# One block for the whole program, the first output projection inside the first attention

**Trace summary.** One profiled execution on the slowest core, in us unless ns is written; L12 is line 12 of the kernel. 1 busy time (PEld: TensorE's weight loads), 2 busy tenths in 40 slices (PEclk: granted clock), 3 DMA queues, 4 the chain that ended last, 5 costly groups with the idle time before them and its releaser, 6 DMA issues.

```text
span 425.8 us, 5362 instructions; the slowest of 8 cores (418.6 to 425.8 us)
## 1 busy us (share of the span) xinstructions
PE 368.9 (87%) x1859; PEld 257.7 (61%) x1859; DVE 260.2 (61%) x477; ACT 211.4 (50%) x365; POOL 180.4 (42%) x256
## 2 busy tenths in 40 slices
PE   1699989999999887599999999998799999996562
PEld 1576653333333225487878789776688888885351
DVE  4548997788888713517567554545755767556322
ACT  1532244777777684033334232574766786666010
POOL 3480059853554600105151510071668766675300
PEclk9999995999999898879999999999999999998956
DMA  8955340443311102700300205413044234520000
GB/s 213 322 120 102 61 75 3 76 77 72 59 24 43 62 2 46 275 2 0 100 0 0 100 1 199 139 53 146 0 197 175 105 125 190 199 99 0 0 2 25
DMA packets 13738, 37.08 MB, mean 87 GB/s; under 512 B 3036, under 2 KB 3180, under 8 KB 11408
## 3 DMA queue, kind: packets, MB, share of 16 engines
q1 hardware_dynamic: 13424, 36.35, 28.4%
q10 hardware_dynamic: 288, 0.39, 0.5%
HBM read 30.05 MB, written 0.26 MB: 71 GB/s over the span
## 4 chain that ended last, share of the span: by engine, by line
PE 26%; DVE 16%; ACT 10%; issue 5%; DMA 2%; POOL 2%; POOLq 0%; SPq 0%; DVEq 0%
PE psum L222 13%; PE psum L1075 5%; PE psum L1061 3%; ACT psum L1671 3%; DVE m_up L1740 3%; ACT qk L1637 3%; DMA x_res<-in_x 2%; DVE m_down L1740 2%; DVE statsC L1186 2%; DVE psum L1755 1%; DVE l_negmax L1758 1%; POOL rstdC L989 1%; PE psum L1547 1%; ACT m_gate L1677 1%; DVE ternary L1198 1%
## 5 line engine op out<-in xcount | busy, mean ns | idle before, releaser
L746 DVE TENSOR_REDUCE negmax<-psum 128x2 f32<-128x1024 f32 x64 | 75.6, 1218 | 15.7 <-PE psum L544 15.1
L1464 POOL TENSOR_TENSOR spare<-ctx,spare 128x2048 fp32r<-128x2048 f32 x7 | 32.3, 4617 | 24.3 <-ACT spare L1665 24.3
L1464 POOL TENSOR_TENSOR qk<-ternary,qk 128x2048 fp32r<-128x2048 f32 x8 | 36.8, 4603 | 11.8 <-ACT qk L1637 11.8
L989 POOL TENSOR_TENSOR rstdC<-vepsC,neghalf 128x1 f32<-128x1 f32 x16 | 8.8, 551 | 77.3 <-DVE vepsC L1194 77.3
L853 ACT ACTIVATE x_res<-psum 128x512 f32<-128x512 f32 (+1 forms) x56 | 34.2, 663 | 13.7 <-PE psum L563 13.0
L853 ACT ACTIVATE wkv_raw<-psum 128x512 f32<-128x512 f32 (+1 forms) x58 | 33.8, 635 | 11.1 <-PE psum L563 10.9
L222 PE MATMUL psum<-spare,m_down 128*128 128x512 f32 x132 | 34.7, 415 | 2.6 <-DVE m_down L1740 2.6
L1740 DVE TENSOR_TENSOR m_up<-psum,m_gate 128x512 fp32r<-128x512 f32 (+1 forms) x32 | 18.4, 618 | 27.9 <-ACT m_gate L1677 20.4
L222 PEld LDWEIGHTS psum<-spare,m_down 128*128 128x128 f32 x132 | 25.3, 197 | 10.7 <-DVE m_down L1740 4.5
L1740 DVE TENSOR_TENSOR m_down<-psum,m_down 128x512 fp32r<-128x512 f32 (+1 forms) x24 | 16.5, 690 | 18.8 <-ACT m_down L1655 13.7
L1075 PE MATMUL psum<-m_down,qk 128*128 128x512 f32 x96 | 24.3, 401 | 0.0
(11 more groups left out here) (241 smaller groups left out, 945.4 us busy)
## 6 DMA issues: line engine op xcount, KB each, us to landing
ternary<-in_wq SPq DMA_DIRECT2D x7, 1024.0 KB, 6.8
ctx<-in_wo SPq DMA_DIRECT2D x7, 1024.0 KB, 4.9
m_up<-qk SPq DMA_DIRECT2D x30, 64.0 KB, 2.3
spare<-qk SPq DMA_DIRECT2D x24, 64.0 KB, 2.4
v<-in_x SPq DMA_DIRECT2D x2, 512.0 KB, 5.3
ctx<-in_qkvw SPq DMA_DIRECT2D x1, 1024.0 KB, 8.9
wkv_raw<-in_qkvw SPq DMA_DIRECT2D x1, 1024.0 KB, 12.6
x_res<-in_qkvw SPq DMA_DIRECT2D x1, 1024.0 KB, 16.8
```

The source lines that it names most:

```text
L746: dve.tensor_reduce(negmax[t % 2][:, q, 2 * pair:2 * pair + 2], psum[:, 2 * pair:2 * pair + 2, :], AX_X, ALU.max, negate=True).then_inc(ma ...
L989: pool.tensor_tensor(rstd[:, n, :], veps[:, n, :], neghalf[:, :], ALU.pow).then_inc(rstd_ok[n], 1)
L1464: pool.tensor_tensor(flat(lo), flat(raw), flat(hi).bitcast(F32), ALU.subtract).then_inc(sem, 1)
```

**Starting point.**

- time, median of 2 runs: 431.31 us (430.26 to 432.37)
- the profiled execution's own time: 427.86 us
- its span on the slowest core: 425.8 us (cores: 418.6 to 425.8)
- PE busy: 368.9 us (87%)
- VectorE (DVE) busy: 260.2 us (61%)
- ScalarE (ACT) busy: 211.4 us (50%)
- GpSimd (POOL) busy: 180.4 us (42%)
- PE in the chain that ended last: 26%

**Reference program.**

```python
def _L0_attn_ref(x, attn_qkvw, attn_qkvb, attn_ow, attn_ob):   # x: (2, 512, 512), 32 heads of 16
    qkv = (x @ attn_qkvw + attn_qkvb).reshape(B, S, 3, HEADS, hd)
    ...
    scores = jnp.einsum('bhqd,bhkd->bhqk', q, k) * scale
    probs = jax.nn.softmax(scores, axis=-1)
    ctx = jnp.einsum('bhqk,bhkd->bhqd', probs, v)
    ctx = jnp.transpose(ctx, (0, 2, 1, 3)).reshape(B, S, H)
    return ctx @ attn_ow + attn_ob
...
x = x + _layernorm(_L0_attn_ref(_layernorm(x), ...))   # first attention
x = x + _layernorm(_L0_ffn_ref(_layernorm(x), ...))    # gate, up and down: ternary octonion matrices
x = x + _layernorm(_L1_attn_ref(_layernorm(x), ...))   # second attention, causal, 32 heads of 128
x = x + _layernorm(_L1_ffn_ref(_layernorm(x), ...))    # linear layer with routed low-rank part
```

**Change tried.** One block holds the whole program; the later stages use the semaphores of the first with an offset, and small tiles are shared. The output projection moves into the first attention: two turns of heads make one chunk of 128 columns of ctx0, which is transposed in bank 7 and split into wkv_hi and wkv_lo. Three chunks of the projections of token tiles 0 and 1 stand ahead of the last two weightings, those of tiles 2 and 3 around the last chunk's transposes, and the last chunk of all four at the end. Matmuls on a tile of ones (keep_busy) run ahead of and between the first transposes. The values' weights are loaded ahead of the gate, up and down weights; the values' bias is added once per token tile; x_res is loaded in two parts behind the last weighting, and ob earlier. The diff, cut to its core:

```diff
+OUT_BANK = (4, 5, 0, 1)
...
             with nc.Block() as block:
                 @block.sync
                 def _(sp):
+                    front.sync(sp)
                     mid.sync(sp)
                     last.sync(sp)
...
+    def chunk_at(n):
+        return (n - NB - C_TURN_LAG - 1) // (2 * NB) if n > NB + C_TURN_LAG and (n - NB - C_TURN_LAG - 1) % (2 * NB) == 0 else None
...
         sp.dma_start(raw[1], w_v[:, :, D:2 * D]).then_inc(w_in[1], 16)
+        sp.dma_start(raw[2], w_v[:, :, 2 * D:3 * D]).then_inc(w_in[2], 16)
         sp.dma_start(gate, a["gateT"]).then_inc(tern_in, 16)
...
-            sp.dma_start(raw[2], w_v[:, :, 2 * D:3 * D]).then_inc(w_in[2], 16)
...
+        pool.wait_ge(bias_v_in, 16)
+        for t in range(NT):
+            pool.wait_ge(v_rows_ok, t + 1)
+            pool.tensor_tensor(v0[:, t, :], v0[:, t, :], v_bias[:, :], ALU.add).then_inc(v_biased, 1)
...
+        def turn_maxima(t):
+            pe.wait_ge(msplit_ok, t + 1)
+            if t in (4, 6):
+                pe.wait_ge(chunk_lo_ok, t // 2 - 1)
...
+        def keep_busy(times):
+            for _ in range(times):
+                mm = pe.matmul(bank[7], fresh[0][:, K_SIDE, 0:P], fresh[0][:, K_SIDE, :], start=True, stop=True)
+            return mm
+
+        def turn_chunk(c):
+            pe.wait_ge(normed, 2 * c + 2)
+            for q in range(QT):
+                mm = pe.transpose(bank[7][:, q * P:(q + 1) * P], ctx0[:, q, c * P:(c + 1) * P], ident[:, :])
+            mm.then_inc(bridge.c_turned, 1)
+
+        def project_out(t, chunks):
+            pe.wait_ge(chunk_lo_ok, max(chunks) + 1)
+            if 0 in chunks:
+                pe.wait_ge(ow_lo_ok, KC)
+                pe.wait_ge(exped, ALONE * G + (24 if t < 2 else 26))
+            toks = slice(t * P, (t + 1) * P)
+            mm = three(pe, bank[OUT_BANK[t]], [(wkv_hi[:, c, toks], wkv_lo[:, c, toks], ow_hi[:, c, :], ow_lo[:, c, :])
+                                               for c in chunks], start=(0 in chunks), stop=(KC - 1 in chunks))
+            if KC - 1 in chunks:
+                mm.then_inc(bridge.o_done, 1)
+
+        pe.wait_ge(ones_ok, 1)
+        keep_busy(10)
         pe.wait_ge(ident_ok, 1)
         for t in range(QT):
...
+            if t == 1:
+                keep_busy(5)
+        keep_busy(7).then_inc(busy_done, 1)
...
+            if n == BLOCKS + BEHIND - 1:
+                project_out(0, range(KC - 1))
+            elif n == BLOCKS + BEHIND:
+                project_out(1, range(KC - 1))
             if weigh is not None and n >= BLOCKS:
                 context(weigh)
             t = turn_after(n, C_TURN_LAG)
             if t is not None:
                 turn_context(t)
+            if chunk_at(n) is not None:
+                turn_chunk(chunk_at(n))
         turn_context(T - 1)
+        project_out(2, range(KC - 1))
+        turn_chunk(KC - 1)
+        project_out(3, range(KC - 1))
+        for t in range(NT):
+            project_out(t, range(KC - 1, KC))
...
+        def chunk_low(c):
+            dve.wait_ge(chunk_hi_ok, c + 1)
+            dve.tensor_tensor(wkv_lo[:, c, :], bank[7], wkv_hi[:, c, :].bitcast(F32), ALU.subtract).then_inc(chunk_lo_ok, 1)
...
+        def chunk_high(c):
+            act.wait_ge(bridge.c_turned, c + 1)
+            act.activation(wkv_hi[:, c, :], bank[7], ACT.Copy).then_inc(chunk_hi_ok, 1)
...
     def sync(sp):
-        sp.dma_start(ob[:, :], a["ob"].rearrange("(a n) -> a n", a=1).to_broadcast([P, D])).then_inc(x_in, 16)
-        sp.dma_start(x_res[:, :, :], a["x"].rearrange("(t p) h -> p t h", p=P)).then_inc(x_in, 16)
+        sp.wait_ge(bridge.weighted, 6 * NT)
+        sp.dma_start(ob[:, :], a["ob"].rearrange("(a n) -> a n", a=1).to_broadcast([P, D])).then_inc(ob_in, 16)
+        sp.wait_ge(bridge.weighted, 8 * NT)
+        sp.dma_start(x_res[:, 0:1, :], x_v[:, 0:1, :]).then_inc(x_in0, 16)
+        sp.dma_start(x_res[:, 1:NT, :], x_v[:, 1:NT, :]).then_inc(x_in1, 16)
...
         def before():
-            for t in range(NT):
-                turn(ctx0[:, t, :], bank[C_BANK + t], c_turned)
-            for t in range(NT - 1):
-                project(t)
             turn_x1(0)
-            project(NT - 1)
-            pe.wait_ge(y_ok, NT - 1)
+            pe.wait_ge(bridge.built, BUILDS)
```

More of the change, by code:

```diff
@@ L92, with at @@
 OCT = octonion_table()
+OUT_BANK = (4, 5, 0, 1)
+@dataclass
+class Since:
+    sem: object
+    base: int
+    def at(self, n):
+        return self.sem, self.base + n
+@dataclass
+class Over:
+    x_normed: Since
+    x_turned: Since
+    x_high: Since
+    x_low: Since
+    stat: Since
+    aggr: Since
+    eps: Since
+    rstd: Since
+    weights_in: list
+    x_in: list
+    bias_in: Since
+    value_bias_in: Since
+    weights_high: Since
+    q_low: Since
+    k_low: Since
+    v_low: Since
+    bias_scaled: Since
+    projected: Since
+    out_high: Since
+    out_low: Since
+    values_done: Since
+    value_rows: Since
+    biased: Since
+    busy: Since
+    cleared: Since
+    ternary_in: Since
+    summed: Since
+    totalled: Since
+    means: Since
+    down_mean: Since
+    limits: Since
+    scales: Since
+    above: Since
+    minus: Since
+    zeroed: Since
+    ident: Since
 @dataclass
@@ L157, in program @@
         ident = sb(whole, "ident", [P, P])
-        neghalf = sb(whole, "neghalf", [P, 1])
+        halves = sb(whole, "neghalf", [P, NT])
+        neghalf = halves[:, 0:1]
+        norm = (sb(whole, "ln_stats", [P, 4, 6]), sb(whole, "ln_mv", [P, 4, 2]), sb(whole, "ln_eps", [P, 4]),
+                sb(whole, "ln_rstd", [P, 4]))
+        small = [sb(whole, f"small{i}", [P, 4, 4]) for i in range(3)]
         xT_hi = sb(whole, "xT_hi", [P, KC, TOK], F32R)
@@ L178, in program @@
         with ExitStack() as tmp:
[L179 to L182, removed]
+            y2, ob = rows
             tT_hi = sb(tmp, "tT_hi", [P, KC, P], F32R)
@@ L185, in program @@
             bridge = Bridge(*sems(tmp, "M_wkv_lo M_wq0_lo M_wv_lo M_wk_in M_h_lo M_d_done M_y2 M_x2_turned M_x_turned M_xT_lo "
[L186 to L190, removed]
+                                       "M_early_done M_built M_weighted M_c_turned M_o_done"))
+            front, over = heads_and_attention0(nc, tmp, sb, sems, psum, bank, a, ident, halves, norm, small, xT_hi, xT_lo, x_res, wkv, qk,
+                                         v0, ctx0, tern[:, ABOVE_AT:], scales, parts, signs, mats, ow_hi, ow_lo, spare, rows,
+                                         bridge)
+            mid = middle(nc, tmp, sb, sems, bank, a, ident, neghalf, norm, x_res, ctx0, xT_hi, xT_lo, tern, scales, wkv,
+                         qk, v0, mats, spare, ob, tT_hi, tT_lo, y2, bridge)
+            last = layer1(nc, tmp, sb, sems, psum, bank, a, ident, neghalf, norm, small, xT_hi, xT_lo, x_res, wkv, tern, ctx0,
+                          m_gate, m_up, m_down, qk, spare, ob, tT_hi, tT_lo, y2, bridge, over, out)
             with nc.Block() as block:
@@ L248, in load_head, with heads_and_attention0 @@
                      ).then_inc(sem, 16)
-def heads_and_attention0(nc, st, sb, sems, psum, bank, a, ident, neghalf, xT_hi, xT_lo, x_res, wkv, qk, v0, ctx0,
-                         above, scales, parts, signs, mats, ow_hi, ow_lo, spare, rows):
+def heads_and_attention0(nc, st, sb, sems, psum, bank, a, ident, halves, norm, small, xT_hi, xT_lo, x_res, wkv, qk, v0, ctx0,
+                         above, scales, parts, signs, mats, ow_hi, ow_lo, spare, rows, bridge):
     G = 4
@@ L302, in heads_and_attention0 @@
     vst += [r[:, :].rearrange("p (t g v) -> p t g v", t=QT, g=G) for r in rows]
-    negmax = [sb(st, f"negmax{i}", [P, QT, G]) for i in range(2)]
+    negmax = small[0:2]
     msplit = sb(st, "max_split", [P, QT, G, 2], F32R)
-    rden = sb(st, "rden", [P, QT, G])
+    rden = small[2]
     N_W = O8 * DH * DI
@@ new lines, in sync, with load, maxima @@
+    def sync(sp):
+        def load(t, heads=range(G)):
+            sp.wait_ge(ones_ok, FILLS[t])
+            if t == 0:
+                sp.wait_ge(busy_done, 1)
+            sp.wait_ge(out_lo, 2 * (t // 2 + 1) if t < SETS else 8)
+            if t == SETS:
+                sp.wait_ge(rescored, NB * G)
+            for h in heads:
+                load_head(sp, stack_of(t, h), qk, t * G + h, stack_in[t % SETS][h // 2])
+        def maxima(t):
+            sp.wait_ge(mrow_ok, t + 1)
+            for h in range(G):
+                rows = head_rows(h, SLOTS, SLOTS + 2)
+                sp.dma_start(stack_of(t, h)[rows, Q_SIDE, :].bitcast(F32), mrow[2 * h:2 * h + 2, :].bitcast(F32)
+                             ).then_inc(max_in, 16)
+        for of, loaded in zip(GROUPS, x_in):
+            sp.dma_start(x_in_rows[:, of, :], x_v[:, of, :]).then_inc(loaded, 16)
+        sp.dma_start(raw[0], w_v[:, :, 0:D]).then_inc(w_in[0], 16)
+        sp.dma_start(bias[:, :], a["qkvb_cols"]).then_inc(small_in, 16)
+        sp.dma_start(raw[1], w_v[:, :, D:2 * D]).then_inc(w_in[1], 16)
```

(207 more changed lines are left out.)

1162 lines of the change are left out of this document (490 added, 672 removed).

**Estimate beforehand.** The prediction took one serial chain from the last weighting to gate_up as the bound: 6 us earlier less 2 for cold matmuls, 1.3 gained at the start, about 1 lost in the loop, given as 4.8 us: 426.5 us, range 421.5 to 430.5.

**Effect.** Run time went down by 1.2%.

Over 19 runs the changed kernel took 428.13 us (median), over 18 runs beside them the kernel before took 431.73 us. The ratio of the two is 0.9883, with a 95% interval of 0.9845 to 0.992: 5.0 us less (0.0117 x 431.73), faster, by under 2%. The ratio is taken from the fast runs, those that no lower clock of a whole die held back; the medians of all runs lie 3.6 us apart. The profiled execution's own time is 428.31 us, its span 426.5 us, on core 2.

A forecast was written before the change was run, and what follows sets the result against it.

The forecast's parts named there:

- The first gate matmul near 180 us: Border after the attention: gate_up was to start near 180 us instead of 186.14, some 6 us earlier.
- VectorE's first add waits for x_res: Border: the first add starts only at 174.54 us, waiting for the x_res transfer; predicted near 171, 3.5 us earlier.
- the two partial projections ahead of the last two weightings delay the last one by 3.3 us: End of the attention: two projections of 9 matmuls, 2.2 us each, push the last weighting's end to near 164.4 us.
- the way from the first add to the transposes stays 6.2 us: Border: the add-to-transposes chain keeps its length (174.54 to 180.73 us); tT_lo, 2.5 us behind the transposes, then bounds gate_up.
- the first gate matmuls pay 2 us for an idle PE: Start of gate_up: its first matmuls take the slow place of twelve that leave, about 2 us, making net 4 us.
- 1.3 us come from the earlier load of the values' weights: Kernel start: ones matmuls save some 2 us on PE, but POOL gains only from the earlier load; 1.3 us taken.
- the chunks inside the loop cost about 1 us: Attention loop, nearly full: two chunks' transposes, copies and subtractions were to cost about 1 us.
- The stalls of about 3 us each on bank 7: Slower case: chunks sharing bank 7 with maxima and contexts stall two or three blocks; with costlier cold gate_up, 434 us.

**Why the prediction came out right, and where it was wrong.**

The main cause of the measured 1.2% is the border between the first attention and the gate and up matmuls. From the last weighting to the first gate matmul it lasted 20.8 to 26.1 us before (mean 23.8), and 16.7 us after, on every core. What stays of that gain is the wait of VectorE's first add for the x_res transfer, 2.0 to 5.6 us of an idle VectorE, by core. With that wait alone taken out of the kernel before (x_res loaded in two parts and waited for at the residual add) the borders of all cores came to 20.8 to 21.7 us, and the time fell by 3.2 us, to 0.9928 (0.9903 to 0.9952). So the wait costs time; but that was measured on a chip on which the kernel before took 438 us, and what share of the 5.0 us it makes is an estimate: by the rows it is 3.0 of the 7.1 us by which the mean border shrank. The wait cost twice: where it was long, PE also stood idle for longer ahead of the transposes (4.56 us against 1.60), and the twelve matmuls behind them took 4.80 us instead of 2.98.

The rest of the gain is the first scores, which start 1.4 us sooner, most of it without the matmuls on ones and so put down to the earlier load of the values' weights. The moved projection took another 4.1 us off the border (20.8 us with the wait gone, on a core whose clock stayed up, to 16.7) and handed more than that back elsewhere: 3.7 us ahead of the last weighting, 0.6 in the loop, 1.6 in slow gate matmuls. What is said of the load and of the moved projection is a sum over rows, not a run of its own.

- The forecast was 4.8 us less than 431.3, with 426.5 as the time; measured were 5.0 us and a median of 428.13. Direction and size hold, but the closeness is partly luck. The terms as written don't give 4.8: 6 us less 2, with 1.3 more and 1 less, is 4.3, or 427.0 us. And they were read on one core, as said below.
- The first gate matmul near 180 us, with the last weighting 3.3 us later than 160.04: that makes a border of 16.7 us, and 16.7 was measured on every core.
- That VectorE's first add waits for x_res and so ends the serial chain: held. Put back into the changed kernel, the same wait lengthened the border from 16.7 to between 18.0 and 19.8 us.
- That the two partial projections ahead of the last two weightings delay the last one by 3.3 us: held, a little too low, with 3.7 us by the rows. With these two moved behind the last weighting, that weighting came 4.0 us earlier on one core (155.56 against 159.54 us), the border stayed at 16.2 to 16.3 us on six cores, and the median span of the cores with a mean clock of 0.945 or more was 414.9 us; in the changed kernel it was 419.2, and 420.0 without the matmuls on ones, on the chip of this run. So they bought nothing where they stood.
- That the way from the first add to the transposes stays 6.2 us, and the first gate matmul comes, by way of tT_lo, 2.5 us behind them: held, with 6.2 (168.90 to 175.10) and 2.6 (to 177.72).
- That the first gate matmuls pay 2 us for an idle PE: held, slightly too high. PE idled 4.21 us ahead of the transposes, the granted clock fell to 0.50, the lower of its two levels, and eight matmuls ran 0.43 us apart instead of 0.23: 1.6 us. With two projections moved into that idle time the clock stayed at 1.00 and this was gone. The Trainium skill, "TensorE: Matmul & The Clock Gate", section "Wait — 56ns, not 53.3ns?", gives 426.7 ns from start to start for 512 columns at the cold clock; the trace agrees (178.28 to 178.71).
- That 1.3 us come from the earlier load of the values' weights, and little from the ones: held as far as can be told. First scores came 1.4 us earlier with the matmuls on ones and 1.2 without, and on one chip the two kernels took 428.05 and 428.27 us.
- That the chunks inside the loop cost about 1 us: 0.6 us, on cores with a full clock there. The stalls of about 3 us each on bank 7, by which it might have ended slower, didn't come.

The step that failed is that one core's timeline stood for the time. The sum was made on the longest core of the profiled execution, and put its gate matmuls near 180 us, 6 us earlier; they came at 177.72, 8.4 us earlier. That core had run from 60 to 70 and from 70 to 80 us at a clock of 0.62 and 0.86 before and ran there at 1.00 after; by this its way from the first scores to the last weighting had been 3.2 us longer than on a core at full clock (126.6 against 123.4). The longest core after the change was another one, at a mean clock of 0.60 from 60 to 90 us, which cost it 7.5 us and hid the gain: 426.5 against 425.8 us. This is no rare thing: in 13 of the 20 executions of the changed kernel whose spans are on record the longest core had a mean clock of 0.927 to 0.941, and the time was 427.3 to 429.1 us; in six it had 0.942 or more, and the time was 422.9 to 424.6. Averaged over cores the rows give 2.6 us less, and the median core fell by 2.5 us. The 4.8 us fits the rows of the core whose border was the longest, 4.9 us less with the clock left out; the forecast had no term for which core ends last, nor for the clock.

Further runs were made on two chips on which the kernel before took 438 us, and there the change was worth more: 428 us against 438 on the one that ran both (0.969, 0.964 to 0.975). On the two together 136 of 176 core spans of the kernel before, and 40 of 56 of it with the x_res wait removed, stood at a mean clock under 0.905, with median spans of 434.5 and 431.7 us; of the changed kernel none of 48, with or without the matmuls on ones none of 152. With the x_res wait put back into the changed kernel it was 8 of 48, and with the two partial projections moved behind the last weighting 18 of 56. This points to something in the change other than the lost wait that keeps the clock up there, but it isn't shown, and which part of the change does it stays open.

**What to carry to other kernels.**

At a serial border, ask of each transfer which instruction first needs its data, and let only that one wait: a wait shared by several transfers made eight cores differ by 5 us at this border, and the core with the longest border was the longest of all. Matmuls moved ahead of the work that the next stage waits for aren't free just because PE waits further on: here they cost 3.7 us. Behind it the same matmuls left the border as short (16.3 us) and kept PE's clock up for the next stage, though the whole kernel wasn't shown to be faster by it. On many cores, sum a change on several of them before taking one core's rows for the time, and ask which core will end last, and at what clock.

**What the runs showed of the hardware.**

The granted clock can fall and stay down while PE is busy. After the change, from 60 to 64 us, PE was busy for 2.6 of 4 us on core 2 and for 2.3 of 4 on core 0. Core 0 stayed at 1.00. Core 2 fell to 0.50, the lower of the two levels, and stayed there from 64 to 86 us with PE 100% busy. What decides which core falls, these rows don't show.

The clock also has stretches at 0.81, between its two levels of 0.50 and 1.00. With only the x_res wait removed, six of eight cores ran 150 us at 0.81 (636 matmul records against 694 on a core at 0.99), with matmuls of 512 columns 0.26 us apart where 0.23 is the full rate; core 0 fell to it from 1.00 at 170 us, amid nine us of back-to-back matmuls. The Trainium skill, "TensorE: Matmul & The Clock Gate", section "Seeing it yourself", has a peak-current limit that takes a whole die to 13/16 of the clock (81.2%). The level agrees with the rows; the whole die doesn't, as on the second die two cores stood at 0.81 and two at 0.98 and 0.99 over the same 150 us, and there the measurement decides.
